# Local attention: the queries' inverse norm moved into the exponential's scale, and the value projection moved ahead of the transposes

## The diff under test

`qk_normed` becomes `k_normed`: only keys are multiplied by their inverse norm. The queries are transposed from `rot_a` as GpSimd leaves them, so VectorE's first rotation of a slot waits for the transposes of the queries in that slot (`tq`). Their inverse norm becomes the `scale` of the exponential, and VectorE multiplies the negated maxima of the scores by it (`exp_bias`) for the exponential's bias. `rnorm` gets two buffers. On TensorE the value projection moves ahead of the transposes of queries and keys, and the transposes of the probabilities move ahead of the scores; ScalarE copies the values ahead of the queries and keys. The queries' and keys' transposes swap ring banks. On VectorE the keys' multiplication stays last in the slot, and the queries', which stood before the division of the outputs, is gone.

```diff
--- before.py
+++ after.py
@@ -445,8 +445,8 @@
 
 
 def attention_sems(steps):
-    per = dict(w_in=1, tab=2, xst=1, hps=1, ht=1, qkps=2, vps=1, sq=2, ssq=2, ssm=1, rot=2, rn=1, radd=2, qkn=2, tq=1, tk=1, eq=1, ek=1, ev=1, sc=1,
-               nmx=1, ex=2, pt=2, ept=2, pv=1, d3=2, ot=1, eot=1, wo=1, xadd=1)
+    per = dict(w_in=1, tab=2, xst=1, hps=1, ht=1, qkps=2, vps=1, sq=2, ssq=2, ssm=1, rot=2, rn=1, radd=2, kn=1, tq=1, tk=1, eq=1, ek=1, ev=1, sc=1,
+               nmx=1, nb=1, ex=2, pt=2, ept=2, pv=1, d3=2, ot=1, eot=1, wo=1, xadd=1)
     made = {k: steps("att_" + k, v) for k, v in per.items()}
     made["vx"] = [steps(f"att_vx{t}") for t in range(TB)]
     return made
@@ -465,13 +465,14 @@
         xst = [sb(f"xst{u}", [P, P], ctx=ctx) for u in range(2)]
         SQ = sb("squares", [P, 2 * INNER], ctx=ctx)
         ss = sb("sumsq", [P, 16], ctx=ctx)
-        rn = sb("rnorm", [P, 16], ctx=ctx)
+        rn = sb("rnorm", [P, 2, 16], ctx=ctx)
         A1 = sb("rot_a", [P, 2 * INNER], ctx=ctx)
         A2 = sb("rot_b", [P, 2 * INNER], ctx=ctx)
-        QKN = sb("qk_normed", [P, 2 * INNER], ctx=ctx)
+        KN = sb("k_normed", [P, INNER], ctx=ctx)
         QT = sb("qt", [P, NG, P], ctx=ctx)
         VX = [sb(f"vx{t}", [P, HEADS, DH + 1], ctx=ctx) for t in range(TB)]
         mx = sb("score_neg_max", [P, HEADS], ctx=ctx)
+        nb = sb("exp_bias", [P, HEADS], ctx=ctx)
         PP = sb("probs", [P, HEADS, P], ctx=ctx)
         PT = sb("probs_t", [P, HEADS, P], ctx=ctx)
         rec = sb("rec", [P, HEADS], ctx=ctx)
@@ -504,7 +505,7 @@
 
 
 
-        USES = [("q", 2, 0, "eq", 1), ("k", 2, 1, "ek", 1), ("v", 1, 0, "ev", 1), ("p0", 3, 1, "ept", 1),
+        USES = [("v", 1, 0, "ev", 1), ("q", 2, 1, "eq", 1), ("k", 2, 0, "ek", 1), ("p0", 3, 1, "ept", 1),
                 ("p1", 3, 0, "ept", 2)]
 
 
@@ -553,7 +554,7 @@
 
                         rotated(0)
                         pool.wait_ge(q["ssm"].sem, q["ssm"].at(item(1)))
-                        pool.tensor_tensor(rn[:, :], ss[:, :], mhalf[:, :], ALU.pow).then_inc(q["rn"].sem, 1)
+                        pool.tensor_tensor(rn[:, (t - 1) % 2, :], ss[:, :], mhalf[:, :], ALU.pow).then_inc(q["rn"].sem, 1)
                         rotated(1)
                 run(pool, slot)
 
@@ -575,14 +576,20 @@
                             last = pe.matmul(QK[:, k * INNER:(k + 1) * INNER], HT[:, (t - 1) % TB * P:((t - 1) % TB + 1) * P],
                                              wq[:, k * INNER:(k + 1) * INNER], start=True, stop=True)
                             last.then_inc(q["qkps"].sem, 1)
+                    if has(1):
+                        ring_wait(pe, "v", item, has)
+                        pe.matmul(R[0][:, :], HT[:, (t - 1) % TB * P:((t - 1) % TB + 1) * P], wq[:, 2 * INNER:],
+                                  start=True, stop=True)\
+                            .then_inc(q["vps"].sem, 1)
                     if has(2):
 
                         for k, (use, done) in enumerate((("q", "tq"), ("k", "tk"))):
-                            pe.wait_ge(q["qkn"].sem, q["qkn"].at(item(2), k + 1))
+                            ok = q["kn" if k else "radd"]
+                            pe.wait_ge(ok.sem, ok.at(item(2), 1))
                             ring_wait(pe, use, item, has)
                             for p in range(NG):
-                                last = pe.transpose(R[k][:, p * P:(p + 1) * P],
-                                                    QKN[:, k * INNER + p * P:k * INNER + (p + 1) * P], ident[:, :])
+                                last = pe.transpose(R[1 - k][:, p * P:(p + 1) * P],
+                                                    (KN if k else A1)[:, p * P:(p + 1) * P], ident[:, :])
                             last.then_inc(q[done].sem, 1)
                     if has(4):
                         pe.wait_ge(q["d3"].sem, q["d3"].at(item(4)))
@@ -590,10 +597,6 @@
                             last = pe.transpose(TO[:, p * P:(p + 1) * P],
                                                 ON[:, 2 * p:2 * p + 2, :].rearrange("p a b -> p (a b)"), ident[:, :])
                         last.then_inc(q["ot"].sem, 1)
-                    if has(1):
-                        ring_wait(pe, "v", item, has)
-                        pe.matmul(R[0][:, :], HT[:, (t - 1) % TB * P:((t - 1) % TB + 1) * P], wq[:, 2 * INNER:], start=True, stop=True)\
-                            .then_inc(q["vps"].sem, 1)
                     if has(2):
 
                         t2 = (t - 2) % TB
@@ -608,6 +611,14 @@
                                 pe.matmul(SC[queries, par, :, :], mk[rows, 5, rows],
                                           mk[rows, own_mask, :].unsqueeze(1).to_broadcast([WIN, NG, P]),
                                           start=True, stop=False, skip_group_check=True)
+                    if has(3):
+                        for k in range(2):
+                            pe.wait_ge(q["ex"].sem, q["ex"].at(item(3), k + 1))
+                            ring_wait(pe, f"p{k}", item, has)
+                            for p in range(4):
+                                last = pe.transpose(R[1 - k][:, p * P:(p + 1) * P], PP[:, 4 * k + p, :], ident[:, :])
+                            last.then_inc(q["pt"].sem, 1)
+                    if has(2):
                         pe.wait_ge(q["eq"].sem, q["eq"].at(item(2)))
                         pe.wait_ge(q["ek"].sem, q["ek"].at(item(2)))
                         settle(pe, ready)
@@ -623,13 +634,6 @@
                                 last = pe.matmul(SC[WIN:P, par, p, :], QT[rows, p, WIN:P], KT[rows, u, p, :],
                                                  start=False, stop=True, skip_group_check=True)
                         last.then_inc(q["sc"].sem, 1)
-                    if has(3):
-                        for k in range(2):
-                            pe.wait_ge(q["ex"].sem, q["ex"].at(item(3), k + 1))
-                            ring_wait(pe, f"p{k}", item, has)
-                            for p in range(4):
-                                last = pe.transpose(R[1 - k][:, p * P:(p + 1) * P], PP[:, 4 * k + p, :], ident[:, :])
-                            last.then_inc(q["pt"].sem, 1)
                     if has(0):
                         pe.wait_ge(q["xst"].sem, q["xst"].at(item(0)))
                         if has(1):
@@ -668,15 +672,20 @@
                                 act.wait_ge(q["ssq"].sem, q["ssq"].at(item(2), k + 1))
                             act.wait_ge(q["qkps"].sem, q["qkps"].at(item(1), k + 1))
                             act.activation(SQ[:, io], QK[:, io], ACT.Square).then_inc(q["sq"].sem, 1)
+                    if has(1):
+                        t1 = (t - 1) % TB
+                        act.wait_ge(q["vps"].sem, q["vps"].at(item(1)))
+                        act.activation(VN[t1][:, :, 0:DH], R[0][:, :].rearrange("p (h d) -> p h d", d=DH), ACT.Copy)\
+                            .then_inc(q["ev"].sem, 1)
                     if has(2):
                         u = t % 2
                         act.wait_ge(q["tq"].sem, q["tq"].at(item(2)))
                         if has(3):
                             act.wait_ge(q["sc"].sem, q["sc"].at(item(3)))
-                        act.activation(QT[:, :, :].rearrange("p a b -> p (a b)"), R[0][:, :], ACT.Copy)\
+                        act.activation(QT[:, :, :].rearrange("p a b -> p (a b)"), R[1][:, :], ACT.Copy)\
                             .then_inc(q["eq"].sem, 1)
                         act.wait_ge(q["tk"].sem, q["tk"].at(item(2)))
-                        act.activation(KT[:, u, :, :].rearrange("p a k -> p (a k)"), R[1][:, :], ACT.Copy)\
+                        act.activation(KT[:, u, :, :].rearrange("p a k -> p (a k)"), R[0][:, :], ACT.Copy)\
                             .then_inc(q["ek"].sem, 1)
                     if has(4):
                         act.wait_ge(q["ot"].sem, q["ot"].at(item(4)))
@@ -684,11 +693,6 @@
                             act.wait_ge(q["wo"].sem, q["wo"].at(item(5)))
                         act.activation(OT[:, :, :].rearrange("p a b -> p (a b)"), TO, ACT.Copy)\
                             .then_inc(q["eot"].sem, 1)
-                    if has(1):
-                        t1 = (t - 1) % TB
-                        act.wait_ge(q["vps"].sem, q["vps"].at(item(1)))
-                        act.activation(VN[t1][:, :, 0:DH], R[0][:, :].rearrange("p (h d) -> p h d", d=DH), ACT.Copy)\
-                            .then_inc(q["ev"].sem, 1)
                     if has(3):
                         for k in range(2):
                             act.wait_ge(q["pt"].sem, q["pt"].at(item(3), k + 1))
@@ -703,13 +707,15 @@
                         act.activation(HT[64:P, t * P + 1:(t + 1) * P + 1], HP[64:P, :], ACT.Copy)\
                             .then_inc(q["ht"].sem, 1)
                     if has(2):
-                        act.wait_ge(q["nmx"].sem, q["nmx"].at(item(2)))
```

(37 more changed lines are left out.)

## The program it belongs to

```python
def l2norm(t):
    return t / jnp.clip(jnp.linalg.norm(t, axis=-1, keepdims=True), 1e-12)
...
def _layer(x, wqkv, qs, ksc, wo, lg, lb, w1, b1, w2, b2):
    h = shift_token(x)
    qkv = h @ wqkv
    q, k, v = jnp.split(qkv, 3, axis=-1)
    q, k, v = (to_heads(q), to_heads(k), to_heads(v))
    q = l2norm(q) * qs
    k = l2norm(k) * ksc
    q, k = rotary_xpos(q, k)
    o = local_attention(q, k, v)      # scores of q * 8 and k, mask, softmax, times v
    o = o.transpose(0, 2, 1, 3).reshape(b, n, INNER)
    x = x + o @ wo
...
```

## Baseline

| | |
|---|---|
| time, median of 3 (lowest to highest) | 2976.43 us (2975.08 to 2976.82) |
| profiled execution: its time, its span | 2984.23 us, 2982.2 us |
| TensorE matmuls busy | 2583.0 us, 87% of the span |
| VectorE busy | 2329.6 us, 78% |
| ScalarE busy | 1757.8 us, 59% |
| GpSimd busy | 1168.7 us, 39% |
| granted TensorE clock, 300 to 600 us | 1.00 |

### One profiled run, no edit

How to read it: one execution, slowest core, us unless ns; L and a number is a source line. 1 busy time by engine, 2 the same in 40 slices (tenths; PEclk the granted TensorE clock), 3 DMA queues, 4 the chain that set the end, 5 groups by cost and what they waited for, 6 DMA issues and landing times. The chain is left out here.

```text
span 2982.2 us, 70670 instructions
## 1 busy us (share of the span) xinstructions
PE 2583.0 (87%) x22498; PEld 1642.6 (55%) x22592; DVE 2329.6 (78%) x6144; ACT 1757.8 (59%) x4106; POOL 1168.7 (39%) x895
## 2 busy tenths in 40 slices
PE   5699999998989999999897367999999996887787
PEld 2466666665646666666564134555555553444443
DVE  7799999996669999999665377777777772888877
ACT  7677777774447777777543373555555554443433
POOL 6666666662236666666323240000000001333323
PEclk8799999999999999999998566999999998888878
DMA  3111111110011111111100321222212210000000
GB/s 94 28 32 29 29 29 32 29 29 21 0 24 29 29 29 32 29 29 29 28 0 0 106 85 61 66 55 61 60 57 66 59 42 1 8 12 8 11 8 15
DMA packets 66284, 103.29 MB, mean 35 GB/s; under 512 B 16404, under 2 KB 42576, under 8 KB 61392
## 3 DMA queue, kind: packets, MB, share of 16 engines
q1 hardware_dynamic: 65088, 100.73, 12.8%
q10 hardware_dynamic: 1040, 0.52, 0.1%
HBM read 49.58 MB, written 16.78 MB: 22 GB/s over the span
## 5 line engine op out<-in xcount | busy, mean ns | idle before, releaser
L1437 DVE TENSOR_REDUCE maxima<-scores_a 128x1 f32<-128x512 f32 (+3 forms) x1024 | 430.6, 483 | 137.3 <-PE scores_a L1335 136.0
L552 POOL TENSOR_TENSOR rot_a<-rot_a,rot_b 128x512 f32<-128x512 f32 x256 | 325.7, 1272 | 368.6 <-DVE rot_b L750 368.6
L1417 ACT ACTIVATE probs_t<-scores_b 128x1024 f32<-128x1024 f32 x256 | 261.9, 1023 | 290.8 <-PE scores_b L1384 288.5
L556 POOL TENSOR_TENSOR rnorm<-sumsq,mhalf 128x16 f32<-128x16 f32 x128 | 372.5, 2910 | 15.0
L732 DVE TENSOR_TENSOR qk_normed<-rot_a,rnorm 128x512 f32<-128x512 f32 x256 | 311.2, 1217 | 17.9 <-POOL rnorm L556 6.1
L712 ACT ACTIVATE probs<-scores_ps,score_neg_max 128x128 f32<-128x128 f32 x1024 | 277.9, 382 | 4.6 <-DVE score_neg_max L769 1.4
L1317 POOL COPY values_quad<-S 128x128 f32 (+1 forms) x64 | 18.7, 293 | 649.0 <-PE o_t_quad L1348 649.0
L575 PE MATMUL qk_ps<-wq,ht 128*128 128x512 f32 x512 | 259.8, 631 | 11.0 <-issue 5.9
L1333 PE MATMUL scores_a<-k_stack,q_stack 96*128 96x512 bf16 (+3 forms) x1024 | 243.4, 314 | 26.4 <-issue 16.6
L697 ACT ACTIVATE probs_t<-ring 128x512 f32<-128x512 f32 x256 | 138.9, 595 | 154.1 <-PE ring L631 154.1
L1637 PE MATMUL experts<-w_routed,u_t 128*128 128x512 f32 x384 | 213.9, 687 | 11.2 <-DVE acc L1789 11.2
(11 more groups left out here) (198 smaller groups left out, 6415.4 us busy)
## 6 DMA issues: line engine op xcount, KB each, us to landing
vx<-v SPq DMA_DIRECT2D x256, 130.0 KB, 2.3
q_stack<-qk_split SPq DMA_DIRECT2D x96, 192.0 KB
k_stack<-qk_split SPq DMA_DIRECT2D x96, 192.0 KB
qk_split<-qk_parts SPq DMA_DIRECT2D x16, 768.0 KB, 3.7
out_dram<-out SPq DMA_DIRECT2D x16, 256.0 KB, 2.3
wq<-in_L_ffn_wqkv SPq DMA_DIRECT2D x3, 768.0 KB, 4.7
q_stack<-neg_max_parts SPq DMA_DIRECT2D x96, 8.0 KB, 1.9
w_routed<-in_L_ffn_Wr SPq DMA_DIRECT2D x1, 1024.0 KB, 5.3
```

The costliest lines, as they stand in the source:

```text
L552: pool.tensor_tensor(A1[:, io], A1[:, io], A2[:, io], ALU.add).then_inc(q["radd"].sem, 1)
L556: pool.tensor_tensor(rn[:, :], ss[:, :], mhalf[:, :], ALU.pow).then_inc(q["rn"].sem, 1)
L1417: act.activation(PT[u][c][:, 0:1024], B[:, 0:1024], ACT.Exp).then_inc(ex.sem, 1)
L1437: last = dve.tensor_reduce(MX[g][:, hh % GH, i:i + 1], A[:, OFF[i]:OFF[i] + (i + 1) * P], AX, ALU.max)
```

## Timing with the edit

The kernel now needs 2.5% more time.

The changed kernel takes 3050.05 us (median of 4 runs, 3049.49 to 3063.84) against 2976.05 us for the kernel before (4 runs, 2975.08 to 2976.82). The ratio is 1.025, with a 95% interval from 1.023 to 1.0269: 74 us slower. The forecast was 3040 us.

A forecast was written before the change was run, and what follows sets the result against it. A ring through VectorE and TensorE was taken to set the slot: terms summed to 9.59 us, taken as 9.53 against 9.04. Over 128 slots that adds about 63 us to 2976, predicting 3040 us, range 3005 to 3062.

The forecast's parts named there:

- VectorE set the slot before the change: In steady local attention, VectorE runs in order almost without a stop and sets the slot of 9.04 us.
- taking the queries' multiplication away frees it: Per slot, keys alone keep 0.7 to 1.2 of 2.43 us; VectorE alone could then do a slot in about 8 us.
- the rotation's ring: First rotation, stream transpose, query, key and value projections, queries' transposes, next slot's first rotation: 9.59 us summed, 9.53 taken.
- The terms: Rotation to stream transpose 3.94 us, to query projection 2.22, query/key projections 1.82, value projection 0.91, transposes 0.60, handoff about 0.1.
- the exponential's own chain: Softmax: maximum, bias, exponentials and squares, estimated under 9 us a slot, so hidden behind the rotation's ring.
- The other side: Unseen ring slack lets the slot fall to some 8.6 us, set by the softmax chain; 2920 us; faster by over 0.2%: 0.10.

## Review

### Why the prediction was right, and where it was not

The main cause: the change closes a ring of waits through VectorE and TensorE that is longer than VectorE's round of 9.06 us was, and a second one, through the softmax, that is as long. In the changed kernel the queries are transposed straight from the tile that the rotation writes, so a slot's first rotation waits for those transposes, and the value projection stands ahead of them. VectorE idles 1.8 us a slot ahead of that rotation (55.8 us in 31 slots), and the slot is 9.62 us where it was 9.06. With the first ring opened (a second tile for the rotated queries, with GpSimd's addition of the keys kept clear of the bias) the slot is still 9.60 us, with the second shortened (the exponential without its scale operand) it is 9.62, and with both 9.31 us. With the value projection and the other moves on TensorE and ScalarE taken back, and the norm part (the queries' inverse norm in the exponential's scale, and the rotation's wait) kept whole, the slot is 8.96 us and the kernel 0.4% faster than before the change (ratio 0.9958, 0.9943 to 0.9973), not 2.5% slower. The moves alone, without the norm part, cost 1.0% (slot 9.31 us). So it is the two together: the parts alone add up to about 0.55%, the whole costs 2.5%.

Point by point:

- **That VectorE set the slot before the change, and that taking the queries' multiplication away frees it.** Right: before, its longest wait was 0.3 us a slot, for TensorE, and its busy time in 300 us fell from 278.82 to 216.47. The size was somewhat off. The forecast had 2.43 us for the two multiplications, allowed that of the keys 0.7 to 1.2, and put VectorE's work for a slot at about 8 us. The queries' multiplication took 1.75 us, as it met GpSimd's addition, and that of the keys 0.68, before and after, and VectorE is now busy 6.9 us a slot (216.47 of 300 us, at 9.62 us a slot). It made no difference to the time, as VectorE's work no longer sets the slot.
- **That the rotation's ring sets the new slot, 9.59 us by the sum and 9.53 as taken.** Right, and this is the step that carried the forecast: in all 31 slots between 300 and 600 us it is the transposes that end the rotation's wait. The terms measured 3.93 + 2.23 + 1.83 + 0.85 + 0.71 = 9.55 us, each within 0.1 of its forecast. What was missing is one slot in four: TensorE's first projection starts late in it, and it takes 9.81 us. The engines' loops have bodies of four slots, so this is probably the turn of the loop, which no run tests (timeline of the changed kernel; "issue" means that the engine waited for nothing that the profile shows):

```profile
507.72 0.33 PE L641 MATMUL qk_ps<-ident,xst 128*128 128x128 f32 x1
...
510.24 1.95 PE L576 MATMUL qk_ps<-wq,ht 128*128 128x512 f32 x4 [0.20 <-issue]
```

  That is 2.52 us from stream transpose to query projection, and 2.23 in the other slots. In the kernel before, TensorE wasn't on the limiting path, and no slot was more than 0.1 us longer than the others. A quarter of 0.26 us over 128 slots is 8 us, most of the gap between the forecast 3040 and the measured 3050.
- **That the exponential's own chain is under 9 us and hides.** Wrong, though it did no harm to the time. The chain that was summed, through squares, rotation, maximum and bias, is 2.75 + 0.67 + 3.79 + 1.72 = 8.93 us where it limits, in the kernel with the norm part alone. But there is another, which the forecast didn't follow: exponential, squares, value copy, keys' transposes, scores, maximum, bias. With a second tile for the rotated queries, and GpSimd's addition of the keys held back so as not to disturb the bias, the rotation's ring is gone and the kernel takes 3043.43 us, ratio 1.022 (1.0188 to 1.0252), with a slot of 9.60 us. So the changed kernel has a second ring that allows it no more than the first does: 9.60 us against 9.62. Two things were left out of the sum: the exponential is slower by 87 ns each with a tile as its scale (382 to 469 ns), 0.7 us a slot, and the change puts the value copy and the probabilities' transposes into that round. Here the forecast had luck: had this ring come out longer than the other, the time would have been missed.
- **That the slower exponential isn't the cause, as the forecast implies by leaving it out.** Shown: without the scale operand (the queries' norm then left out of the result) it falls from 469 to 384 ns, and the slot of the changed kernel stays at 9.62 us. It costs only when the rotation's ring is opened: then the slot is 9.60 us with it and 9.31 without.
- **The other side, a slot of 8.6 us and 2920 us.** It was out of reach. Even with both rings opened the new order gives 9.31 us. The timeline has a third ring of 9.25 us there, TensorE's own work and its wait, between value projection and keys' transposes, for the copy out of the bank that they share (10.9 us in 300). The new order alone, on the kernel before, has the same wait and the same slot; no run takes the wait away.

What isn't settled: the moves on TensorE and ScalarE were tried only all together, so the shares of the value projection's move and of the probabilities' transposes' move aren't told apart by a run. The split of the rotation's ring says that the projection's part in it is 0.85 us.

### What to carry to other kernels

When a copy or a scaling between two engines is dropped and the reader works from the writer's tile itself, a wait from reader back to writer appears. Sum the whole round through every engine's in-order work between the two, and ask what else was put ahead of the reader: here the value projection, independent work, stood for 0.85 us of a ring of 9.55, and with it and the moves beside it a 0.4% gain became a 2.5% loss, while TensorE's busy time fell. Before opening a ring, sum the next longest ones as well, and look at what moves earlier with it: a second tile for the rotated queries opened the first ring here and made VectorE and GpSimd collide (3162.37 us), and with the collision away it brought nothing (3043.43 us), as the second ring was as long. And a mean can hide two sizes: look at the single rows of an operation before taking half of it away.

### What the runs showed of the hardware

- In these traces VectorE's multiplication with both inputs in SBUF and GpSimd's addition do not run side by side. With a second tile for the rotated queries, the 128x8 bias multiplication, 0.17 us alone, took 1.06 us when GpSimd's 1.27 us addition had begun 0.23 us before it, and ended with it; held apart by a wait of GpSimd, it took 167 ns again and the kernel went from 3162.37 to 3043.43 us. The maximum, whose input is in PSUM, overlapped the same addition (564.09 to 565.31 against 565.12 to 566.39) and took 1.22 us as everywhere. The Trainium skill, page "SBUF — State Buffer", section "Who interferes with whom", states that a VectorE instruction with two SBUF inputs contends with a GpSimd instruction that reads SBUF, and that issue order decides who blocks; the trace agrees for the addition, which was there first each time. It does not for GpSimd's power operation on `sumsq`, also read from SBUF: in the changed kernel the bias multiplication at 566.71 ran in 0.17 us inside that operation's span (564.37 to 567.28), and the measurement decides.
- The same meeting stood in the kernel before: the queries' 128x512 multiplication, begun 0.06 us behind the 1.27 us addition, took 1.75 us in each slot, and that of the keys, which met none, 0.68.
- A tile as the exponential's scale, beside one as its bias, costs 87 ns an instruction (382 to 469 ns, 128x128 from PSUM). The Trainium skill, page "ScalarE: Activation LUTs", section "What ACT_TABLE_LOAD costs", states about 93 ns for each pointer operand; the runs agree within 10 ns. With eight short exponentials in a slot this came to 0.7 us.
